# Second attention layer's scores: three products of float32r parts in place of four of half-precision parts

**Profile.** The page is one execution under the profiler, slowest core; times in us unless marked ns, Lnnn a source line. Parts: engine busy times, 40 slices in busy tenths (PEclk is TensorE's granted clock), DMA queues, the critical chain, the costliest instruction groups (busy, mean ns, idle before and its releaser), DMA issues.

```text
span 3252.4 us, 73488 instructions
## 1 busy us (share of the span) xinstructions
PE 3110.8 (96%) x31964; PEld 1578.3 (49%) x31964; DVE 2275.3 (70%) x2548; ACT 1394.3 (43%) x1472; POOL 485.4 (15%) x221
## 2 busy tenths in 40 slices
PE   6999999999999999999999999999999999999997
PEld 3555555554355455545345555454434455555441
DVE  3677776686776776678767776767866777776766
ACT  2333333556433333356633333335563333334554
POOL 1000001352000000236000000024401000013530
PEclk8999999999999999999999999999999999999999
DMA  3001010111111010011111110102012010000001
GB/s 112 15 25 26 21 26 16 53 29 39 46 52 28 22 26 22 19 58 27 38 46 50 26 26 22 26 15 61 21 41 74 22 27 23 23 25 20 22 18 35
DMA packets 178406, 107.31 MB, mean 33 GB/s; under 512 B 81452, under 2 KB 147116, under 8 KB 178088
## 3 DMA queue, kind: packets, MB, share of 16 engines
q1 hardware_dynamic: 178088, 102.60, 12.0%
HBM read 93.12 MB, written 9.42 MB: 32 GB/s over the span
## 4 chain that ended last, share of the span: by engine, by line
PE 83%; DVE 8%; ACT 3%; issue 3%; DMA 2%; SPq 1%; POOL 0%; ACTq 0%; DVEq 0%; POOLq 0%
PE scores L700 19%; PE o_acc L712 19%; PE work L739 12%; PE work L733 12%; PE work L782 10%; PE work L668 5%; DVE acc L879 3%; PE work L771 3%; ACT probs L812 2%; PE work L760 1%; DVE tile_max L863 1%; PE work L765 1%; PE work L775 1%; DVE stats L899 1%; PE work L792 1%
## 5 line engine op out<-in xcount | busy, mean ns | idle before, releaser
L812 ACT ACTIVATE probs<-scores 128x1024 f32<-128x1024 f32 (+1 forms) x768 | 980.6, 1309 | 512.6 <-PE scores L700 506.7
L863 DVE TENSOR_REDUCE tile_max<-work 128x2 f32<-128x1024 f32 x496 | 606.7, 1223 | 481.3 <-PE work L668 478.6
L879 DVE TENSOR_TENSOR acc<-acc,probs 128x1024 f32<-128x1024 f32 (+1 forms) x544 | 859.1, 1579 | 32.9 <-ACT probs L812 10.2
L712 PE MATMUL o_acc<-probs,v_tok 128*64 128x512 f32 (+1 forms) x4096 | 772.4, 607 | 0.2 <-ACT probs L812 0.2
L994 POOL TENSOR_TENSOR inv<-sumsq,power 128x16 f32<-128x16 f32 x64 | 186.2, 2909 | 1998.2 <-DVE sumsq L942 1998.2
L782 PE MATMUL work<-wo,o_sum 128*32 128x512 f32 (+1 forms) x2072 | 399.6, 600 | 34.5 <-issue 19.5
L712 PEld LDWEIGHTS o_acc<-probs,v_tok 128*64 128x64 f32 (+1 forms) x4096 | 164.8, 122 | 346.4 <-issue 334.9
L964 DVE TENSOR_TENSOR resid<-work,resid 128x512 f32<-128x512 f32 x384 | 261.6, 685 | 90.7 <-PE work L782 90.6
L700 PE MATMUL scores<-q_high,k_high 32*128 32x512 f16 (+1 forms) x2048 | 308.6, 392 | 16.1 <-ACT probs L812 14.2
L700 PE MATMUL scores<-q_high,k_low 32*128 32x512 f16 (+1 forms) x2048 | 302.4, 383 | 0.0
L700 PE MATMUL scores<-q_low,k_high 32*128 32x512 f16 (+1 forms) x2048 | 301.7, 382 | 0.0
(11 more groups left out here) (78 smaller groups left out, 2654.4 us busy)
## 6 DMA issues: line engine op xcount, KB each, us to landing
recip<-rows_dram SPq DMA_DIRECT2D x380, 64.0 KB, 2.2
stage<-in_x_dram SPq DMA_DIRECT2D x8, 1024.0 KB, 6.8
wq<-in_L_xattn_Wq_dram SPq DMA_DIRECT2D x32, 256.0 KB, 2.8
resid<-in_x_dram SPq DMA_DIRECT2D x8, 1024.0 KB, 5.3
wo<-in_L_xattn_Wo_dram SPq DMA_DIRECT2D x32, 256.0 KB, 2.8
out_dram<-resid SPq DMA_DIRECT2D x8, 1024.0 KB, 4.2
wk<-in_L_xattn_Wk_dram SPq DMA_DIRECT2D x32, 192.0 KB, 2.5
wv<-in_L_xattn_Wv_dram SPq DMA_DIRECT2D x32, 192.0 KB, 2.5
```

The source lines that it names most:

```text
L712: mm = pe.matmul(o_acc[h * d:(h + 1) * d, :], v_tok[par][:, kt, h * d:(h + 1) * d], probs[:, unit_slot(t, n, kt, h // 2), h % 2, :], start ...
L812: act.activation(block_probs(t, n, kt), scores[:, 2 * (no % 2):2 * (no % 2) + g, :], ACT.Exp, scale=(1.0, float(D1) ** 0.5 / QK_SCALE ** 2 ...
L863: dve.tensor_reduce(tile_max[:, qt, :, n:n + 1], maxima_banks(e), AX.X, ALU.max, negate=True).then_inc(dve_freed, 1)
L879: dve.tensor_tensor(a, block_probs(t, n, 0) if kt == 1 else a, block_probs(t, n, kt), ALU.add).then_inc(add_ok, units)
```

**Old kernel.**

| what | value |
|---|---|
| time, median of 3 (lowest to highest) | 3254.33 us (3251.52 to 3255.21) |
| the profiled execution's time | 3254.17 us |
| its span in the profile | 3252.4 us |
| PE busy | 3110.8 us (96%) |
| DVE busy | 2275.3 us (70%) |
| ACT busy | 1394.3 us (43%) |
| chain that ended last: PE; DVE; ACT | 83%; 8%; 3% |
| chain that ended last, scores (L700, both layers) | 19% |
| 595 to 700 us (layer 1 of batch 0): PE; DVE; ACT busy | 100.52; 83.25; 59.92 us |
| 3190 to 3236 us (last halves of layer 1): PE; DVE; ACT busy | 36.62; 31.74; 27.43 us |
| granted PE clock, 595 to 700 and 3190 to 3236 us | 1.00 |

**Task.**

```python
# layer 0
h = _layernorm(x, gamma, beta)
Q = (h @ Wq).reshape(B, NQ, N_HEADS, HEAD_DIM)
K = (context @ Wk).reshape(B, NC, N_HEADS, HEAD_DIM)
V = (context @ Wv).reshape(B, NC, N_HEADS, HEAD_DIM)
attn = jnp.einsum('bihd,bjhd->bhij', Q, K)
attn = jax.nn.softmax(attn, axis=-1) * scale
vals = jnp.einsum('bhij,bjhd->bihd', attn, V).reshape(B, NQ, INNER)
out = vals @ Wo + bo
return x + out
# layer 1
xn = x * jax.lax.rsqrt(jnp.mean(x * x, axis=-1, keepdims=True) + EPS_RMS) * norm_w
q = (xn @ wq).reshape(B, T_dec, N_HEADS, HEAD_DIM)
kv = (encoder_out @ wkv).reshape(B, T_enc, 2, N_HEADS, HEAD_DIM)
k, v = (kv[:, :, 0], kv[:, :, 1])
q = _rotate(q, cos, sin)
k = _rotate(k, cos, sin)
q = q / jnp.maximum(jnp.linalg.norm(q, axis=-1, keepdims=True), EPS_L2)
k = k / jnp.maximum(jnp.linalg.norm(k, axis=-1, keepdims=True), EPS_L2)
logits = jnp.einsum('bqhd,bkhd->bhqk', q, k) * scale
attn = jax.nn.softmax(logits, axis=-1)
out = jnp.einsum('bhqk,bkhd->bqhd', attn, v).reshape(B, T_dec, D_Q)
return residual + out @ wout
```

**Patch.** Layer 1's parts of q and k become float32r, as layer 0's are, in the same buffers: there is one set of `high` and `low`, where the two sets lay over each other before. Its scores are three products (high·high, low·high, high·low of k and q); the product of the two low parts is gone. All four heads of a block still use 32 rows of PE each.

```diff
-F16 = mybir.dt.float16
...
         for i in range(2):
-            with ExitStack() as scope:
-                for n in ("k", "q"):
-                    high[0, n, i] = sb(f"{n}_high{i}", [P, S], F32R, scope)
-                    low[0, n, i] = sb(f"{n}_low{i}", [P, S], F32R, scope)
-            with ExitStack() as scope:
-                for n in ("k", "q"):
-                    high[1, n, i] = sb(f"{n}1_high{i}", [P, S], F16, scope)
-                    low[1, n, i] = sb(f"{n}1_low{i}", [P, S], F16, scope)
-            room = sb(f"operands{i}", [P, 4, S])
+            for n in ("k", "q"):
+                high[n, i] = sb(f"{n}_high{i}", [P, S], F32R)
+                low[n, i] = sb(f"{n}_low{i}", [P, S], F32R)
...
-                kh, kl, qh, ql = high[l, "k", par], low[l, "k", par], high[l, "q", par], low[l, "q", par]
+                kh, kl, qh, ql = high["k", par], low["k", par], high["q", par], low["q", par]
...
                 if l == 0:
                     products = ((kh, qh), (kl, qh), (kh, ql), (None, shift[par]))
                 else:
-                    products = ((kh, qh), (kl, qh), (kh, ql), (kl, ql))
+                    products = ((kh, qh), (kl, qh), (kh, ql))
...
-                    act.activation(high[TURN[e.t][1], e.kind[0], par][:, tokens(e.i)], w, ACT.Copy).then_inc(high_ok, 1)
+                    act.activation(high[e.kind[0], par][:, tokens(e.i)], w, ACT.Copy).then_inc(high_ok, 1)
...
-                    dve.tensor_tensor(low[l, n, par][:, tokens(e.i)], w, hi.bitcast(F32) if l == 0 else hi, ALU.subtract).then_inc(dve_freed, 1)
+                    dve.tensor_tensor(low[n, par][:, tokens(e.i)], w, hi.bitcast(F32), ALU.subtract).then_inc(dve_freed, 1)
```

More of the change, by code:

```diff
@@ L667, in rowmax @@
                     r = slice(h * D0, (h + 1) * D0)
-                    mm = pe.matmul(maxima_banks(e)[:, h, :], high[0, "q", par][r, tile(half * HT + qt)], high[0, "k", par][r, tokens(n)],
+                    mm = pe.matmul(maxima_banks(e)[:, h, :], high["q", par][r, tile(half * HT + qt)], high["k", par][r, tokens(n)],
                                    start=True, stop=True)
@@ L949, in entry @@
                 if e.kind in HIGHS:
-                    l, n, par = TURN[e.t][1], e.kind[0], e.t % 2
-                    hi = high[l, n, par][:, tokens(e.i)]
+                    n, par = e.kind[0], e.t % 2
+                    hi = high[n, par][:, tokens(e.i)]
                     dve.wait_ge(work_full, e.full)
                     dve.wait_ge(high_ok, e.high)
-                    dve.tensor_tensor(low[l, n, par][:, tokens(e.i)], w, hi.bitcast(F32) if l == 0 else hi, ALU.subtract).then_inc(dve_freed, 1)
+                    dve.tensor_tensor(low[n, par][:, tokens(e.i)], w, hi.bitcast(F32), ALU.subtract).then_inc(dve_freed, 1)
                 elif e.kind in ("kr", "qr"):
```

**Outcome.** The edit hardly moved the run time (-0.35%).

The changed kernel takes 3242.61 us (median of 6 runs, 3241.19 to 3245.04) against 3255.27 us (6 runs, 3251.52 to 3257.81) for the kernel before in the same session. The ratio is 0.9965 with a 95% interval of 0.9955 to 0.9975: faster by 12.7 us between the medians, where 40 us were forecast. The profiled execution took 3242.83 us with a span of 3241.0 us.

What follows compares the result with a forecast made beforehand. The prediction took PE to bound layer 1 nearly everywhere. Shorter scores save 45 us in all, the first weight load and DVE take back 4 to 8 us, leaving about 40 us: 3214 us, range 3197 to 3238.

Steps and rivals of the forecast that it cites:

- PE sets the pace of layer 1 nearly everywhere: Layer 1, 595 to 700 us: PE is busy for 100.52 of 105 us, its groups following without a gap.
- one product in four goes: Layer 1's scores: dropping one of four products removes at most 0.22 us in each of 256 blocks, 56 us.
- Float32r runs on four 32-row tiles side by side: Layer 1's scores: four narrow float32r tiles run together as layer 0's two wide ones do, about 0.23 us a step.
- two and two: Layer 1's float32r tiles pair up: 0.46 us a product, about 130 us added, 3385 us; slower by over 0.2%: chance 0.11.
- Three products at 0.23 us: Layer 1's scores per block: 0.69 us in place of 0.86, so 0.17 to 0.18 us less, 45 us in all.
- may show 0.09 us longer: First weight load of a block's scores where PE waits for ACT: 0.09 us more; with DVE's lateness, 4 to 8 us back.
- DVE, busy for 83.25 of 105 us, will now and then be late: Layer 1: DVE sometimes late; together with the first weight load this takes back 4 to 8 us.
- The parts cost ACT and DVE the same in either type: Writing the parts on ACT and DVE: same cost in either type, since it reads float32 from PSUM.

**Why the prediction was wrong.**

The forecast was 3214 us, the measured time 3242.61, and 3255.27 for the kernel before. The direction was right, the size three times too large. The main cause: the first float32r product of every block costs 0.10 us more than the forecast had for it (a first step of 0.336 us in the median of the 256 blocks, where the step behind it takes 0.231), so a block's scores became 0.07 us shorter and not 0.17 to 0.18. What was saved then reached the end only in part.

*PE sets the pace of layer 1 nearly everywhere; one product in four goes, at most 0.22 us in each of 256 blocks, 56 us.* Right for the block: with the fourth product alone taken away from the half-precision kernel, a block's scores fell from 0.97 to 0.75 us. Too strong for the time: that kernel took 3225.11 us against 3251.54 us for the kernel before, 26.4 us of 55. The forecast read the groups of PE from 595 to 700 us as without a gap; PE stood idle there for 4.5 of the 105 us, 3.3 of them ahead of three output products.

*Float32r runs on four 32-row tiles side by side as on two of 64, at 0.23 us a product; two and two, with 3385 us, is the other side.* Right. The middle steps are 0.23 to 0.24 us and the four tiles' loads overlap.

*Three products at 0.23 us make a block's scores 0.17 to 0.18 us shorter, 45 us.* This is the step that failed, and it is the main cause of the result: the block became only 0.07 us shorter, 18.7 us in all (256 x 0.073). The sum took the step from the middle of a row of float32r products for every step. The first product of each block starts behind matmuls of another shape, and its weight load begins together with it: a load of 182 ns in float32r and of 91 ns in half precision. The first step is 0.105 us longer than the next in float32r and 0.010 in half precision, so of either load some 0.08 us doesn't show, and the 91 ns between them do. So the head costs 0.10 us in every block: 256 x 0.10 = 26 us. A half-precision product of zeros put ahead of the three float32r ones gave 1.02 us a block and 3262.29 us; the same zeros put behind them gave 1.13 us and 3279.00 us, with the same instructions. A fourth float32r product behind the three (3280.38 us) added 0.23 us to a block, no second head. That the load's length is what counts, and not something else of the type at the head, is read from the loads' times; no run changed the length alone.

The forecast did see a load that "may show 0.09 us longer", but only where PE waits for ACT, and put 4 to 8 us on it together with DVE. Under-sizing this term is the error: it is paid in all 256 blocks, also where PE doesn't wait. The trace of the kernel before had it in layer 0. Timeline, a row of float32r products that begins with the maxima of line 668:

```profile
407.12 0.19 PEld L668 LDWEIGHTS work<-k_high,q_high 64*128 64x128 f32 x2 [0.17 <-issue]
407.12 0.49 PE L668 MATMUL work<-k_high,q_high 64*128 64x512 f32 x2
...
407.46 0.40 PE L700 MATMUL scores<-q_high,k_high 64*128 64x512 f32 x2
...
407.69 0.39 PE L700 MATMUL scores<-q_high,k_low 64*128 64x512 f32 x2
```

The first step is 0.34 us, the next 0.23.

The Trainium skill, in "TensorE: Matmul & The Clock Gate", section "Weight-path perf modes — Fast Weight Load (FWL) and DoubleRow", says that the fast load is on for 128 weights of a type other than FP32 and measured about twice as fast. The traces agree in the ratio, 182 ns against 91 for 128 columns, if float32r counts as FP32 there; no run here loaded a third type on these tiles. The Trainium skill, in "TensorEngine Tiling (Array Packing)", section "Key Properties", says that a change of the tiling mode drains the engine; that fits a head that nothing hides, but no run here tried it apart, and the kernel before changes tiles at the same place with a first step only 0.01 us over the next.

*DVE, busy for 83.25 of 105 us, will now and then be late, and this takes back a few us.* The mechanism was right; that the size was too is luck: 18.7 us went away in the blocks and 12.7 at the end, so 6 us were given back, of a saving less than half as large as forecast, and in the profiled execution some 1.6 us of them went to a fall of the granted clock to 0.50 at 650.80 us. The rate was under-sized. With the half-precision fourth product taken away alone, 55 us went away in the blocks and 26.4 at the end, so 45 us in the blocks would hardly have made 40. The place is a row of DVE work of fixed length, from a rotation's sums over two additions and the low part to the normalised output sums: 9.20 us in both kernels, after which PE starts its output product. PE comes earlier and waits longer, 1.06 us in place of 0.84. With DVE's additions halved in layer 1, the row got shorter with the scores, all but its last 2.09 us, and the same fourth product was worth 42.4 us (3216.41 against 3174.02). That relief also frees the buffers of the exponentials earlier, which wasn't tried apart. What takes the other 13 of the 55 us wasn't tried; in the traces, 15 blocks beside layer 0's row maxima, where PE waits for DVE's `tile_max`, show no gain in any kernel, some 3 us (an estimate: 15 x 0.216).

*The parts cost ACT and DVE the same in either type.* Right: the low part took 0.68 us in both and DVE was busy 2275.3 and 2277.4 us.

**What to carry to other kernels.**

Price a row of matmuls as head, steps and tail, each from its own place in a trace: the step from the middle of a longer row leaves out the weight load that its neighbours don't hide, and a row of three pays that head as often as a row of eight. When a type is changed, ask first how long the load is, then how often a row begins, and put a product with a short load at the head if there is one. And an engine that is 96% busy is still held elsewhere for part of its blocks: find the rows of work of fixed length on its partner (here 9.20 us on DVE, over the scores of three blocks), since what is saved within them comes back as waiting.

**What the runs showed of the hardware.**

Where a half-precision product stands decides 16.7 us: the same products took 3262.29 us with it first in each block and 3279.00 with it last. Weight loads of the next product on the same rows ran beside the running product throughout, 0.19 us within a step of 0.23. And when DVE's additions in layer 1 were halved, POOL was busy 444.0 us in place of 485.4 with the same 221 instructions; POOL's spans in this profile are rough, and the cause wasn't tried.
